# Gates applied to the result rows inside the expert tiles, and the second choice added by accumulating transfers

## The chip, the cores and the metric

One core of a Trainium2 chip (trn2). The metric is the device time of one execution in microseconds (us). The profile shows one execution instruction by instruction. Engines: PE = TensorE, DVE = VectorE, ACT = ScalarE, POOL = GpSimd, SP = SyncE.

## What is computed

The input is 64 images of 64 channels and 16x16 pixels. A layernorm over channels feeds two quantised 3x3 convolutions with batchnorm; their output and the residuals give x. Each of the 16384 pixels is then a token of 64 features, which goes through a mixture of 8 experts, two of them chosen per token:

```python
logits = flat @ router_w.T
topk_probs, topk_idx = top_k(softmax(logits), 2)
topk_probs = topk_probs / (sum(topk_probs) + 1e-09)      # the two gates of a token
h  = silu(flat @ w1[e].T) * (flat @ w3[e].T)             # for expert e, 682 hidden units
y  = h @ w2[e].T
out = gate_first * y_first + gate_second * y_second       # per token
result = x + out
```

The kernel computes only the two chosen experts of each token, not all eight.

## The kernel before

**Norm, conv.** Stripes of 512 pixels (16 of them, two image halves side by side on 128 partitions), handled in 8 pairs of stripes. In the norm stage GpSimd adds the normalised stripe onto x with an accumulating transfer, SBUF to SBUF, 256 KB each (L530, `accum_op=ALU.add`, 16 of them).

**Routing (L950 to L1015, 8 steps, one per pair of stripes).** A step normalises the token rows, computes the logits minus their maximum (`lg`, L981), finds first and second choice, asks TensorE for running positions (L1323, L1326), and turns them into slots (L1002 to L1008). VectorE is one in-order queue here: after L1008 of a step comes L972 of the next. In between it also adds the second convolution onto x (L942, which waits for TensorE's L1273) and quantises for the next convolution (L906, L911). ScalarE takes the square root (L675), the affine of the quantiser (L649), copies of turned expert weights (L685 to L690), x copies (L668) and squares (L671). The steps 0, 6 and 7 are written out, 1 to 5 are a loop. A row is ROW = C + 2 floats: 64 features, the token number (column C) and the number of the first choice (column C + 1). GpSimd writes the rows to the regions of their experts in HBM with indirect transfers (L551, two per 128 tokens, 256 in all).

After the last step ScalarE takes the exponentials of all logits at once (L701, L702) and loads the table of Silu (L703). VectorE makes the map of tiles (L1031 to L1075).

**Expert tiles (L325 to L343).** 68 tiles of up to 512 rows (the last 12 hold two half tiles of 256 rows with two experts). Per tile: SP loads rows and weights; `split` (L1103) makes from each row the place of its result, namely the token number, plus 16384 when the tile's expert is not the first choice; TensorE does L1387 (up) and L1402 (down), ScalarE Silu (L709), VectorE the product (L1126, L1130); then the result is turned into rows, copied out of PSUM by VectorE (L1142), and written to HBM by indirect transfers of GpSimd (L561, 4 per tile, 270 in all). So the HBM tensor `result_rows` holds first all first choices, then all second choices, neither scaled by its gate. GpSimd's order is written out: 100 rows scatters, then 4.5 of them per tile between the scatters of results.

**Final stage (L481 to L496, L577 to L581, L743 to L750, L1170 to L1193, L1425 to L1432).** When all results are written (L482), SP fetches 8 pairs, for each pair the first and the second choice (L486, 16 transfers of 512 KB). VectorE computes the gates of all tokens at once (L1172 to L1178). ScalarE scales the first choices (L748, 16 instructions of 128x64 per pair, each with its gate per partition), GpSimd scales the second choices (L581, one 128x1024 product per pair), VectorE adds both (L1190), TensorE turns the sum (L1430), VectorE adds it onto x (L1185), SP stores (L494, two transfers of 256 KB per pair). All 16 stores stand in SP's queue behind the 16 fetches.

Of the kernel before, what the change touches and what calls it, by code (L numbers as in the profile page):

```python
# [28 lines left out]
def conv_moe_kernel(nc, x, gamma1, beta1, w1, gamma2, beta2, w2, pat, router_w, ew1, ew2, ew3, out):  # L29
# [4 lines left out]
    S = 512  # L34
# [8 lines left out]
    ROW = C + 2  # L43
# [29 lines left out]
    with ExitStack() as ctx:  # L73
# [3 lines left out]
        def sem(name):  # L77
            return ctx.enter_context(nc.semaphore(name))
# [19 lines left out]
        silu_first = sb("silu_first", [128, 1])  # L98
# [36 lines left out]
        lg = sb("logits", [128, NS, GH, E])  # L135
        top2 = sb("second_minus_first", [128, NS, GH])
# [11 lines left out]
        gate = sb("gates", [128, 2, NS, GH])  # L148
        gsum = sb("gate_sum", [128, NS, GH])
# [42 lines left out]
        second = [carve(4) for u in range(2)]  # L192
        ysb = [carve(TH) for u in range(2)]
# [7 lines left out]
        yk = [[t[:, p * GP * C:(p + 1) * GP * C] for p in range(NP)] for t in (yb, cb)]  # L201
# [82 lines left out]
        gate_rdy = sem("gates_ready")  # L284
        g0_rdy = sem("gated_first_ready")
        g2_rdy = sem("gated_second_ready")
        g1_rdy = sem("gated_sum_ready")
# [72 lines left out]

        def gate_of(k, p):
            return gate[:, k, 2 * p:2 * p + 2, :].rearrange("p a g -> p (a g)").unsqueeze(2).broadcast_to([128, GP, C])
# [5 lines left out]
        def _(sp):  # L368
# [115 lines left out]
            for p in range(NP):  # L484
                for k in range(2):
                    sp.dma_start(yk[k][p].rearrange("q (i n) -> q i n", i=2),  # L486
                                 yout[p * 4 * S + k * TOK:(p + 1) * 4 * S + k * TOK, :]
                                 .rearrange("(i q g) c -> q i (g c)", i=2, g=GH)).then_inc(yk_in[p], 16)
# [10 lines left out]
        def _(pool):  # L499
# [75 lines left out]


            pool.wait_ge(gate_rdy, 1)  # L577
            for p in range(NP):
                pool.wait_ge(yk_in[p], 32)
                y = yk[1][p].rearrange("p (g c) -> p g c", g=GP)  # L580
                nc.gpsimd.tensor_tensor(y, y, gate_of(1, p), ALU.mult).then_inc(g2_rdy, 1)  # L581

        @block.scalar
        def _(act):
# [79 lines left out]
            def squares(p):  # L664
                for u in range(2):
                    s = 2 * p + u
                    act.wait_ge(x1_rdy, s + 3)
                    nc.scalar.activation(stripe(xb, s), x1[u][:], ACT.Copy).then_inc(x1_kept, 1)  # L668
                for u in range(2):
                    act.wait_ge(rT_rdy, 2 * p + u + 1)  # L670
                    nc.scalar.activation(sq[:, u, :], rT_ps[u][:], ACT.Square).then_inc(rs_rdy, 1)  # L671

            def route(p, first=False, last=0):
                act.wait_ge(rsd_rdy, 2 * p + 1)
                nc.scalar.activation(st[:, 1, :], st[:, 0, :], ACT.Sqrt).then_inc(rsd_rdy, 1)  # L675
                if not last:
                    for u in range(2):
                        affine(1, 2 * p + 4 + u, u)

                if not first:  # L680
                    wait_apart(act, w_out, 32 * p)
                for b in range(2):
                    n = min(512, WST - 512 * b)
                    act.wait_ge(wt_ps, 3 * p + b + 1)
                    nc.scalar.activation(wstk[:, 512 * b:512 * b + n], w_bank(b)[:, 0:n],  # L685
                                         ACT.Copy).then_inc(wt_sb, 1)
                act.wait_ge(wt_ps, 3 * p + 3)
                nc.scalar.activation(w2s[:, 0:HT, :].rearrange("p k c -> p (k c)"), w_bank(2)[:, 0:HT * C],
                                     ACT.Copy)
                nc.scalar.activation(w2s[0:HR, HT, :], w_bank(2)[0:HR, HT * C:KT * C],  # L690
                                     ACT.Copy).then_inc(wt_sb, 1)
                if last != 1:
                    squares(p + 1)

            for s in range(4):
                affine(1, s, s % 2)
            squares(0)
            pairs(act, route)

            act.wait_ge(ex_go, 1)  # L700
            nc.scalar.activation(lg[:], lg[:], ACT.Exp).then_inc(ex_rdy, 1)  # L701
            nc.scalar.activation(top2[:], top2[:], ACT.Exp).then_inc(ex_rdy, 1)  # L702
            nc.scalar.activation(silu_first[:], half_col[:, 0:1], ACT.Silu)  # L703
# [49 lines left out]
        def _(dve):  # L753
# [195 lines left out]

            def route(p, first=False, last=0):  # L950
                c = r_chain.begin(p, 20)
                wideof = lambda a, n: a.unsqueeze(2).broadcast_to([128, a.shape[1], n])
                rows_p = of_pair(rows_all, p)
                lgs, m2 = of_pair(lg, p), of_pair(top2, p)

                def norm_rows(u):
# [33 lines left out]
                  lambda: V.tensor_scalar(token[:], token[:], float(4 * S), None, ALU.add))  # L990
# [33 lines left out]
            V.memset(mm[:], 0.0).then_inc(ex_go, 1)  # L1024
# [78 lines left out]
            def split(j, u, two=0):  # L1103
                c = d_chain.begin(j, 1)
# [65 lines left out]
            g0, g1 = gate[:, 0], gate[:, 1]  # L1170
            dve.wait_ge(ex_rdy, 2)
            one(V.tensor_reduce(gsum[:], lg[:], AX.X, ALU.add))  # L1172
            one(V.reciprocal(g0, gsum[:]))
            one(V.tensor_tensor(g1, top2[:], g0, ALU.mult))
            one(V.scalar_tensor_tensor(gsum[:], g0, 1e-9, g1, ALU.add, ALU.add))
            one(V.reciprocal(gsum[:], gsum[:]))
            for k in range(2):
                ins = V.tensor_tensor(gate[:, k], gate[:, k], gsum[:], ALU.mult)  # L1178
            ins.then_inc(gate_rdy, 1)

# [6 lines left out]
            for p in range(NP):  # L1187
                dve.wait_ge(g2_rdy, p + 1)
                dve.wait_ge(g0_rdy, p + 1)
                V.tensor_tensor(yk[0][p], yk[0][p], yk[1][p], ALU.add).then_inc(g1_rdy, 1)  # L1190
                if p:
                    add(p - 1)
            add(NP - 1)  # L1193

        @block.tensor
        def _(pe):
# [228 lines left out]
            for p in range(NP):  # L1425
                pe.wait_ge(g1_rdy, p + 1)
                pe.wait_ge(o_rdy, 2 * p + 2)
                for u in range(2):
                    for g in range(G):
                        ins = nc.tensor.transpose(fin_ps[p % 2][u][:, 128 * g:128 * g + 128],  # L1430
                                                  yk[0][p][:, S * u + 128 * g:S * u + 128 * g + 128], ident[:])
                    ins.then_inc(fin_rdy, 1)  # L1432
# [23 lines left out]
```

## Time and profile before

| | us |
|---|---|
| median of 3 runs | 852.25 |
| lowest, highest | 847.70, 852.38 |
| the profiled execution, its device time | 846.57 |
| its span (first to last instruction or transfer) | 844.6 |
| routing, from L942 of step 0 to the first up matmul | 104.7 to 225.7 |
| expert tiles | 225.7 to 791.5 |
| last result scatters, until all have landed | to 800.1 |
| final stage | 800.1 to 844.6 |

The span is 2.0 us shorter than that execution's own time, and that execution was 5.7 us below the median of the runs.

How to read rows: in a timeline row, the first number is the start, the second the duration, in brackets stands the idle time of the engine before and what ended it. PE is the matmul, SPq a transfer issue of SP. In a chain row there are start, length and the piece of work that held up the end.

### The profile page before, as it was taken

Reading aid. Unit: us, or ns where it says so; the run is one execution under the profiler, and the core shown is the slowest. Engines: PE = TensorE matmul, PEld = TensorE weight load, DVE = VectorE, ACT = ScalarE, POOL = GpSimd, SP = SyncE. Lnnn points to the kernel's source line nnn. Section 1 sums busy time; section 2 is a strip of 40 time slices with the busy share of each in tenths; the row PEclk is TensorE's granted clock in tenths of the full one; section 3 lists DMA queues with packets and bytes.
Section 4 is the critical chain, followed back from the end, with each engine's and each line's share of the span. In section 5 each row is a group of like instructions: output and inputs, shape, how many; then the busy total and the mean of one; then the engine's idle time right before and its main releaser. Section 6 shows DMA issues by size and latency. Waiting matters only on the chain.

```text
span 844.6 us, 17550 instructions
## 1 busy us (share of the span) xinstructions
PE 749.0 (89%) x4875; PEld 430.8 (51%) x4875; DVE 553.6 (66%) x1326; ACT 491.9 (58%) x1127; POOL 557.2 (66%) x572
## 2 busy tenths in 40 slices
PE   5959688985499999999999999999999999999534
PEld 3734266664154555545454554545454557777323
DVE  5977578788466565666666565666676666666455
ACT  5836444333266666666666666666666566666285
POOL 3520027777777777777777777777777777777561
PEclk9959889897599999999999999999999999999855
DMA  8760023343344434343343434343334356656096
GB/s 199 133 111 0 0 62 102 112 135 108 103 120 122 127 108 126 110 117 113 112 113 112 121 104 127 114 112 113 112 113 111 113 158 180 191 168 181 26 387 195
DMA packets 84226, 104.98 MB, mean 124 GB/s; under 512 B 27061, under 2 KB 57966, under 8 KB 84176
## 3 DMA queue, kind: packets, MB, share of 16 engines
q1 hardware_dynamic: 65040, 83.17, 34.8%
q0 software_dynamic: 19136, 21.28, 9.3%
q14 instruction: 35, 0.29, 0.1%
q8 instruction: 15, 0.25, 0.1%
HBM read 73.62 MB, written 27.02 MB: 119 GB/s over the span
## 4 chain that ended last, share of the span: by engine, by line
PE 79%; DVE 9%; ACT 5%; issue 4%; DMA 1%; POOL 1%; DVEq 0%; SPq 0%; ACTq 0%; POOLq 0%
PE bank L1387 40%; PE bank L1402 21%; PE bank L1273 7%; ACT y_and_rows L748 4%; PE bank L1368 3%; PE bank L1360 2%; PE bank L1213 2%; PE bank L1218 1%; PE bank L1287 1%; PE bank L1294 1%; PE bank L1229 1%; DVE stats L972 1%; DMA conv_all<-result_rows 1%; DVE y_and_rows L959 0%; DMA w<-expert_w 0%
## 5 line engine op out<-in xcount | busy, mean ns | idle before, releaser
L551 POOL DMA_INDIRECT expert_rows<-y_and_rows,slot_all x256 | 249.4, 974 | 143.8 <-issue 77.2
L1126 DVE TENSOR_TENSOR conv_all<-conv_all,bank 128x512 f32<-128x512 f32 x340 | 233.7, 687 | 165.1 <-ACT conv_all L709 163.6
L1387 PE MATMUL bank<-xT,w 64*128 64x512 f32 (+1 forms) x1608 | 326.4, 536 | 1.8 <-DMA w<-expert_w 1.7
L709 ACT ACTIVATE conv_all<-bank 128x512 f32<-128x512 f32 x340 | 203.0, 597 | 118.3 <-PE bank L1387 118.0
L1387 PEld LDWEIGHTS bank<-xT,w 64*128 64x128 f32 x1608 | 144.9, 187 | 172.1 <-DVE conv_all L1126 85.4
L561 POOL DMA_INDIRECT result_rows<-conv_all,dest_all x142 | 140.1, 986 | 46.7 <-issue 41.8
L1402 PE MATMUL bank<-conv_all,w 128*64 128x256 f32 x1240 | 161.7, 384 | 1.2 <-DVE tile_map L1098 1.2
L1402 PEld LDWEIGHTS bank<-conv_all,w 128*64 128x64 f32 x1240 | 91.1, 136 | 51.6 <-issue 12.6
L720 ACT ACTIVATE xT<-bank 64x256 f32<-64x256 f32 x272 | 102.8, 378 | 14.1 <-PE bank L1360 11.7
L1273 PE MATMUL bank<-quant_padded,conv_w_blocks 128*128 128x512 bf16 x288 | 73.8, 418 | 8.7 <-issue 4.4
L727 ACT ACTIVATE conv_all<-bank 128x256 f32<-128x256 f32 x68 | 26.0, 383 | 86.0 <-PE bank L1402 86.0
L561 POOL DMA_INDIRECT result_rows<-result_rows,dest_all x64 | 63.2, 987 | 19.5 <-issue 19.2
L561 POOL DMA_INDIRECT result_rows<-squares,dest_all x64 | 63.0, 985 | 19.5 <-issue 19.2
L1273 PEld LDWEIGHTS bank<-quant_padded,conv_w_blocks 128*128 128x128 bf16 x288 | 29.7, 106 | 49.2 <-issue 15.4
L1130 DVE TENSOR_TENSOR rstd_wide<-conv_all,bank 42x256 f32<-42x256 f32 x136 | 52.0, 422 | 2.1
L1430 PE MATMUL bank<-ident,y_and_rows 128*128 128x128 f32 x64 | 15.7, 427 | 30.9 <-DVE y_and_rows L1190 30.9
L1402 PE MATMUL bank<-rstd_wide,w 128*64 128x256 f32 x248 | 40.9, 379 | 0.0
L748 ACT ACTIVATE y_and_rows<-y_and_rows,gates 128x64 f32<-128x64 f32 x128 | 30.7, 337 | 13.2 <-DMA conv_all<-result_rows 13.2
L1360 PE MATMUL bank<-ident,conv_all 128*128 128x128 f32 x136 | 26.3, 276 | 5.1 <-DVE conv_all L1117 5.1
L1368 PE MATMUL bank<-ident,conv_all 128*128 128x128 f32 x136 | 29.8, 301 | 0.5 <-ACT conv_all L727 0.5
L1430 PEld LDWEIGHTS bank<-ident,y_and_rows 128*128 128x128 f32 x64 | 12.6, 224 | 34.0 <-DVE y_and_rows L1190 34.0
L530 POOL DMA_DIRECT2D x_all<-y_and_rows x16 | 15.9, 1173 | 20.4 <-DVE y_and_rows L849 20.4
(248 smaller groups left out, 844.7 us busy)
## 6 DMA issues: line engine op xcount, KB each, us to landing
w<-expert_w SPq DMA_DIRECT2D x68, 384.0 KB
w<-expert_w SPq DMA_DIRECT2D x68, 192.0 KB
conv_all<-expert_rows SPq DMA_DIRECT2D x56, 132.0 KB
x_all<-in_x SPq DMA_DIRECT2D x16, 256.0 KB, 4.1
x_all<-y_and_rows POOLq DMA_DIRECT2D x16, 256.0 KB, 4.8
expert_rows<-y_and_rows,slot_all POOLq DMA_INDIRECT x256
y_and_rows<-result_rows SPq DMA_DIRECT2D x8, 512.0 KB, 9.8
conv_all<-result_rows SPq DMA_DIRECT2D x8, 512.0 KB, 10.6
```

Source lines behind the costliest of these rows:

```text
L551: nc.gpsimd.indirect_dma_start(xs, bass.IndirectOffsetOnAxis(ap=slot_all[:, s, k * GH + g:k * GH + g + 1], axis=0), rows_all[:, s, g, :], ...
L561: nc.gpsimd.indirect_dma_start(yout, bass.IndirectOffsetOnAxis(ap=dest_all[:, j, g:g + 1], axis=0), yrow[j % RING][:, g, :], None, bounds_ ...
L709: nc.scalar.activation(sbuf[k % 3], h1_ps[k % 3][:], ACT.Silu).then_inc(silu_rdy, 1)
L720: ins = nc.scalar.activation(xT[u][C * h:C * h + C, TH * t:TH * t + TH], turn_ps[C * t:C * t + C, 0:TH], ACT.Copy)
L748: ins = nc.scalar.activation(y[:, g, :], y[:, g, :], ACT.Copy, scale=gate[:, 0, 2 * p + g // GH, g % GH:g % GH + 1])
L1126: V.tensor_tensor(hbuf[k], sbuf[k % 3], h3_ps[k % 3][:], ALU.mult).then_inc(mul_rdy, 1)
L1130: ins = V.tensor_tensor(hbuf[k][0:HR, rows_], sbuf[k % 3][0:HR, rows_], ps[k % 3][TAIL3:TAIL3 + HR, rows_], ALU.mult)
L1273: ins = mm(conv_ps[u][:], wblk[:, l, t, :], qpad[u][:, :, ky:ky + H, kx:kx + W], start=t == 0, stop=t == TAPS - 1)
L1360: ins = nc.tensor.transpose(turn_ps[:, 128 * q:128 * q + 128], pairs_x[u][:, q, :], ident[:])
L1368: ins = nc.tensor.transpose(turn_ps[:, TH + 128 * q:TH + 128 * q + 128], ysb[u][:, 128 * q:128 * q + 128], ident[:])
L1387: ins = mm(ps[k % 3][:, rows_], w[half, cols], xT[u][half, rows_], start=True, stop=True)
L1402: ins = mm(y_ps[C * e:C * e + C, 0:TH], w2buf[e * two][u][:, i, :], hbuf[i][:, TH * e:TH * e + TH], start=i == 0, stop=i == KT - 1)
```

## The change

What it does:

- A row gets two columns more (ROW = C + 4): the gate of the first choice, and the difference "second gate minus first gate".
- These are computed in every routing step by a new function `gates` (5 VectorE instructions on 128x128 and 128x16), ahead of the wait for positions. The exponentials are taken on ScalarE in every step (`exps`). Two one-column activations per step (`load_table`) load the table of Exp behind the square root, and that of Sqrt behind the squares. The x copies (`keep_x1`) are split off from the squares.
- In the tiles, `split` computes the gate of each row (two VectorE instructions of 128x4 more), and L1142 becomes a product with that gate instead of a copy.
- In the final stage SP fetches only the first choices (8 transfers of 512 KB). GpSimd waits for each and issues an accumulating transfer that adds the second choices from HBM onto them in SBUF. TensorE waits for that. L748, L581, L1190, and L1172 to L1178 are gone.

```diff
-    ROW = C + 2
+    ROW = C + 4
...
             for p in range(NP):
-                for k in range(2):
-                    sp.dma_start(yk[k][p].rearrange("q (i n) -> q i n", i=2),
-                                 yout[p * 4 * S + k * TOK:(p + 1) * 4 * S + k * TOK, :]
-                                 .rearrange("(i q g) c -> q i (g c)", i=2, g=GH)).then_inc(yk_in[p], 16)
+                sp.dma_start(results(p), chosen_rows(0, p)).then_inc(yk_in[p], 16)
...
-            pool.wait_ge(gate_rdy, 1)
             for p in range(NP):
-                pool.wait_ge(yk_in[p], 32)
-                y = yk[1][p].rearrange("p (g c) -> p g c", g=GP)
-                nc.gpsimd.tensor_tensor(y, y, gate_of(1, p), ALU.mult).then_inc(g2_rdy, 1)
+                pool.wait_ge(yk_in[p], 16)
+                nc.gpsimd.dma_start(results(p), chosen_rows(1, p), accum_op=ALU.add).then_inc(ysum_in[p], 16)
...
+            def load_table(f):
+                k = (ACT.Sqrt, ACT.Exp, ACT.Silu).index(f)
+                nc.scalar.activation(table_first[:, k:k + 1], half_col[:, 0:1], f)
...
+            def exps(p):
+                act.wait_ge(ex_go, p + 1)
+                nc.scalar.activation(lg[:], lg[:], ACT.Exp)
+                nc.scalar.activation(top2[:], top2[:], ACT.Exp).then_inc(ex_rdy, 1)
...
                 nc.scalar.activation(st[:, 1, :], st[:, 0, :], ACT.Sqrt).then_inc(rsd_rdy, 1)
+                load_table(ACT.Exp)
...
+                if first:
+                    exps(p)
+                if last != 1:
+                    keep_x1(p + 1)
+                if not first:
+                    exps(p)
                 if last != 1:
                     squares(p + 1)
+                    load_table(ACT.Sqrt)
...
-            act.wait_ge(ex_go, 1)
-            nc.scalar.activation(lg[:], lg[:], ACT.Exp).then_inc(ex_rdy, 1)
-            nc.scalar.activation(top2[:], top2[:], ACT.Exp).then_inc(ex_rdy, 1)
...
-            act.wait_ge(gate_rdy, 1)
-            for p in range(NP):
-                act.wait_ge(yk_in[p], 32)
-                y = yk[0][p].rearrange("p (g c) -> p g c", g=GP)
-                for g in range(GP):
-                    ins = nc.scalar.activation(y[:, g, :], y[:, g, :], ACT.Copy,
-                                               scale=gate[:, 0, 2 * p + g // GH, g % GH:g % GH + 1])
-                ins.then_inc(g0_rdy, 1)
...
+            def gates(p, c, rows_p):
+                total, below = gsum[:, 0], gsum[:, 1]
+                first_gate, change = rows_p[:, :, C + 2], rows_p[:, :, C + 3]
+                dve.wait_ge(ex_rdy, p + 1)
+                c(V.tensor_reduce(total, lg[:], AX.X, ALU.add))
+                c(V.scalar_tensor_tensor(below, total, 1e-9, top2[:], ALU.mult, ALU.add))
+                c(V.tensor_scalar(below, below, 1.0, None, ALU.add))
+                c(V.reciprocal(first_gate, below))
+                V.scalar_tensor_tensor(change, top2[:], -1.0, first_gate, ALU.add, ALU.mult)
...
-                  lambda: V.tensor_scalar(token[:], token[:], float(4 * S), None, ALU.add))
+                  lambda: V.tensor_scalar(token[:], token[:], float(4 * S), None, ALU.add).then_inc(ex_go, 1))
...
+                gates(p, c, rows_p)
                 dve.wait_ge(pos_rdy, p + 1)
...
                     ins = V.tensor_scalar(second[u][:, n * i:n * i + n], xrow[u][:, n * i:n * i + n, C + 1],
-                                          expert_of[:, two, at], float(TOK), ALU.not_equal, ALU.mult)
+                                          expert_of[:, two, at], None, ALU.not_equal)
                 c(ins)
-                V.tensor_tensor(dest_all[:, j, :], second[u][:], xrow[u][:, :, C], ALU.add)
+                c(V.tensor_tensor(gate_change[u], second[u], xrow[u][:, :, C + 3], ALU.mult),
+                  lambda: V.scalar_tensor_tensor(dest_all[:, j, :], second[u], float(TOK), xrow[u][:, :, C],
+                                                 ALU.mult, ALU.add))
+                V.tensor_tensor(gate_of_row[j % 4], gate_change[u], xrow[u][:, :, C + 2], ALU.add)
...
-                V.tensor_copy(yrow[r].rearrange("p (t q) c -> p q t c", t=2),
-                              turn_ps[:, TH:T].rearrange("p (q t c) -> p q t c", q=2, t=2)).then_inc(yr_sb, 1)
+                V.tensor_tensor(yrow[r].rearrange("p (t q) c -> p q t c", t=2),
+                                turn_ps[:, TH:T].rearrange("p (q t c) -> p q t c", q=2, t=2),
+                                gate_of_row[v].rearrange("p (t q) -> p q t", t=2).unsqueeze(3)
+                                .broadcast_to([128, 2, 2, C]), ALU.mult).then_inc(yr_sb, 1)
...
             for p in range(NP):
-                dve.wait_ge(g2_rdy, p + 1)
-                dve.wait_ge(g0_rdy, p + 1)
-                V.tensor_tensor(yk[0][p], yk[0][p], yk[1][p], ALU.add).then_inc(g1_rdy, 1)
-                if p:
-                    add(p - 1)
-            add(NP - 1)
+                add(p)
...
             for p in range(NP):
-                pe.wait_ge(g1_rdy, p + 1)
+                pe.wait_ge(ysum_in[p], 16)
                 pe.wait_ge(o_rdy, 2 * p + 2)
```

## Rows read from the trace of the kernel before

**Rows 1.** The page: busy time of the engines, and the chain by engine.
```profile
PE 749.0 (89%) x4875; PEld 430.8 (51%) x4875; DVE 553.6 (66%) x1326; ACT 491.9 (58%) x1127; POOL 557.2 (66%) x572
...
PE 79%; DVE 9%; ACT 5%; issue 4%; DMA 1%; POOL 1%; DVEq 0%; SPq 0%; ACTq 0%; POOLq 0%
```

**Rows 2.** The chain that ended last, in the final stage (start, length, what).
```profile
800.58 4.42 DMA conv_all<-result_rows
...
805.08 28.04 ACT y_and_rows L748 x117
...
835.84 1.24 DVE y_and_rows L1190
```

**Rows 3.** Timeline, routing steps on VectorE.
```profile
122.76 1.22 DVE L972 TENSOR_REDUCE stats<-squares 128x16 f32<-128x1024 f32 x1 [1.35 <-ACT squares L671]
...
139.23 0.25 DVE L825 RECIPROCAL stats<-stats 128x16 f32<-128x16 f32 x1 [0.28 <-ACT stats L675]
139.52 0.18 DVE L826 SCALAR_TENSOR_TENSOR stats<-stats 128x16 f32<-128x16 f32 x1
...
141.04 0.28 DVE L980 TENSOR_REDUCE route_max<-route_a 128x16 f32<-128x128 f32 x1
...
147.91 0.30 DVE L1002 TENSOR_TENSOR positions<-bank,base 128x136 f32<-128x136 f32 x1 [0.19 <-PE bank L1326]
...
157.25 0.69 DVE L942 SCALAR_TENSOR_TENSOR x<-bank,x_all 128x512 f32<-128x512 f32 x1 [1.46 <-PE bank L1273]
...
197.47 0.30 DVE L1002 TENSOR_TENSOR positions<-bank,base 128x136 f32<-128x136 f32 x1 [0.87 <-issue]
...
207.98 0.30 DVE L1002 TENSOR_TENSOR positions<-bank,base 128x136 f32<-128x136 f32 x1 [1.32 <-issue]
```

**Rows 4.** Timeline, ScalarE in two routing steps and behind the last one.
```profile
124.22 0.22 ACT L675 ACTIVATE stats<-stats 128x16 f32<-128x16 f32 x1 [1.50 <-DVE stats L973]
...
138.98 0.22 ACT L675 ACTIVATE stats<-stats 128x16 f32<-128x16 f32 x1 [3.72 <-DVE stats L973]
...
151.28 0.21 ACT L675 ACTIVATE stats<-stats 128x16 f32<-128x16 f32 x1 [5.22 <-DVE stats L973]
...
209.56 1.06 ACT L701 ACTIVATE logits<-logits 128x1024 f32<-128x1024 f32 x1 [3.21 <-DVE route_pref L1024]
...
210.83 1.28 ACT L703 ACT_TABLE_LOAD   x1
212.12 0.20 ACT L703 ACTIVATE silu_first<-half_col 128x1 f32<-128x1 f32 x1
```

**Rows 5.** Timeline, first tile and one later tile.
```profile
225.72 7.22 PE L1387 MATMUL bank<-xT,w 64*128 64x512 f32 x24 [1.68 <-DMA w<-expert_w]
...
656.79 0.17 DVE L1114 TENSOR_TENSOR dest_all<-conv_all 128x4 int32<-128x4 f32 x1
...
659.03 0.69 DVE L1126 TENSOR_TENSOR conv_all<-conv_all,bank 128x512 f32<-128x512 f32 x1 [1.88 <-ACT conv_all L709]
```

**Rows 6.** Timeline, the last scatter of results that GpSimd waits for.
```profile
791.49 0.98 POOL L561 DMA_INDIRECT result_rows<-conv_all,dest_all  x1 [2.98 <-DVE conv_all L1142]
```

**Rows 7.** Stretches: engines' busy time, then clock, DMA share, GB/s; accumulating transfers.
```profile
43.00:46.00 3.00, 2.01 (x18) 1.75 (x18) 2.66 (x8) 0.64 (x2) 0.86 (x1) 0.99 1.14 193
43.00:48.00 5.00, 3.65 (x30) 2.89 (x29) 4.62 (x13) 1.12 (x4) 1.72 (x2) 0.79 1.06 178
```

**Rows 8.** Stretches of the final stage: fetches, stores in a row, stores of one pair.
```profile
804.00:812.00 8.00, 0.77 (x4) 0.77 (x5) 2.07 (x1) 6.92 (x29) 4.91 (x3) 0.50 1.03 385
...
824.00:826.00 2.00, 0.50 (x3) 0.34 (x3) 1.61 (x2) 2.00 (x10) 0.97 (x1) 0.50 1.09 385
...
832.00:834.00 2.00, 0.70 (x4) 0.70 (x4) 1.98 (x3) 2.00 (x10) 0.00 (x0) 0.50 0.96 241
```

**Rows 9.** Timeline, end of the final stage: turn and addition of the last pair.
```profile
836.99 1.98 DVE L1185 TENSOR_TENSOR x_all<-x_all,bank 128x512 f32<-128x512 f32 x3
837.12 1.57 PEld L1430 LDWEIGHTS bank<-ident,y_and_rows 128*128 128x128 f32 x8 [2.25 <-DVE y_and_rows L1190]
```

More of the change, by code:

```diff
@@ L97, in conv_moe_kernel @@
         pad_rows = sb("pad_rows", [128, 2, ROW])
-        silu_first = sb("silu_first", [128, 1])
+        table_first = sb("table_first", [128, 3])
         xb = sb("x_all", [128, NS * S])
@@ L134, in conv_moe_kernel @@
         rwt = sb("router_T", [128, 2 * E])
-        lg = sb("logits", [128, NS, GH, E])
-        top2 = sb("second_minus_first", [128, NS, GH])
+        lg = sb("logits", [128, GP, E])
+        top2 = sb("second_minus_first", [128, GP])
+        gsum = sb("gate_sum", [128, 2, GP])
         ra = sb("route_a", [128, GP, E])
@@ L147, in conv_moe_kernel @@
         counts = bases[:, SNAPS[0] - 1:NS, :]
-        gate = sb("gates", [128, 2, NS, GH])
-        gsum = sb("gate_sum", [128, NS, GH])
         tm = sb("tile_map_work", [128, 8, LV, E])
@@ L192, in conv_moe_kernel @@
         second = [carve(4) for u in range(2)]
+        gate_change = [carve(4) for u in range(2)]
+        gate_of_row = [carve(4) for v in range(4)]
         ysb = [carve(TH) for u in range(2)]
@@ L199, in conv_moe_kernel, with results, chosen_rows @@
         xT = [sb(f"xT_{u}", [128, T]) for u in range(2)]
-        yk = [[t[:, p * GP * C:(p + 1) * GP * C] for p in range(NP)] for t in (yb, cb)]
+        yk = [yb[:, p * GP * C:(p + 1) * GP * C] for p in range(NP)]
+        def results(p):
+            return yk[p].rearrange("q (i n) -> q i n", i=2)
+        def chosen_rows(k, p):
+            return yout[p * 4 * S + k * TOK:(p + 1) * 4 * S + k * TOK, :].rearrange("(i q g) c -> q i (g c)", i=2, g=GH)
         x_in = [sem(f"x_in{u}") for u in range(2)]
@@ L283, in conv_moe_kernel @@
         yk_in = [sem(f"results_in{p}") for p in range(NP)]
[L284 to L287, printed above, removed]
+        ysum_in = [sem(f"result_sum_in{p}") for p in range(NP)]
         fin_rdy = sem("sum_turned")
@@ L359, in conv_moe_kernel @@
         fin_ps = [bank[0:2], bank[2:4]]
-        def gate_of(k, p):
-            return gate[:, k, 2 * p:2 * p + 2, :].rearrange("p a g -> p (a g)").unsqueeze(2).broadcast_to([128, GP, C])
         NSMALL = 2 + 1 + 1
@@ L662, in _, with keep_x1 @@
             act.wait_ge(aff_rdy, 2)
-            def squares(p):
+            def load_table(f):
+                k = (ACT.Sqrt, ACT.Exp, ACT.Silu).index(f)
+                nc.scalar.activation(table_first[:, k:k + 1], half_col[:, 0:1], f)
+            def keep_x1(p):
                 for u in range(2):
@@ L668, in squares @@
                     nc.scalar.activation(stripe(xb, s), x1[u][:], ACT.Copy).then_inc(x1_kept, 1)
+            def squares(p):
                 for u in range(2):
@@ L691, in route @@
                                      ACT.Copy).then_inc(wt_sb, 1)
+                if first:
[4 more added lines that the diff above has]
+                    exps(p)
                 if last != 1:
                     squares(p + 1)
+                    load_table(ACT.Sqrt)
             for s in range(4):
                 affine(1, s, s % 2)
+            keep_x1(0)
             squares(0)
             pairs(act, route)
-            act.wait_ge(ex_go, 1)
-            nc.scalar.activation(lg[:], lg[:], ACT.Exp).then_inc(ex_rdy, 1)
-            nc.scalar.activation(top2[:], top2[:], ACT.Exp).then_inc(ex_rdy, 1)
-            nc.scalar.activation(silu_first[:], half_col[:, 0:1], ACT.Silu)
+            load_table(ACT.Silu)
             def silu(j, k):
@@ L948, in of_pair @@
                 return v.rearrange("p a g e -> p (a g) e") if len(t.shape) == 4 else v.rearrange("p a g -> p (a g)")
+            def gates(p, c, rows_p):
[7 more added lines that the diff above has]
+                V.scalar_tensor_tensor(change, top2[:], -1.0, first_gate, ALU.add, ALU.mult)
             def route(p, first=False, last=0):
-                c = r_chain.begin(p, 20)
+                c = r_chain.begin(p, 24)
                 wideof = lambda a, n: a.unsqueeze(2).broadcast_to([128, a.shape[1], n])
                 rows_p = of_pair(rows_all, p)
-                lgs, m2 = of_pair(lg, p), of_pair(top2, p)
+                lgs, m2 = lg[:], top2[:]
                 def norm_rows(u):
@@ L1023, in _ @@
             pairs(dve, route)
-            V.memset(mm[:], 0.0).then_inc(ex_go, 1)
             tiles_of, begin, cnt, a, in_, tmp = (tm[:, k] for k in range(6))
@@ L1103, in split @@
             def split(j, u, two=0):
-                c = d_chain.begin(j, 1)
+                c = d_chain.begin(j, 2)
                 dve.wait_ge(xr_in[0][u], (j - u) * 8 + 16)
@@ L1167, in _ @@
             rows_out(NT - 1, 3, (NT - 1) % RING)
[L1170 to L1179, printed above, removed]
             def add(p):
@@ L1430, in _ @@
                         ins = nc.tensor.transpose(fin_ps[p % 2][u][:, 128 * g:128 * g + 128],
-                                                  yk[0][p][:, S * u + 128 * g:S * u + 128 * g + 128], ident[:])
+                                                  yk[p][:, S * u + 128 * g:S * u + 128 * g + 128], ident[:])
                     ins.then_inc(fin_rdy, 1)
```

## The prediction

> **What bounds the kernel now.** I read the page first. TensorE is busy for 89% of the span and carries 79% of the chain that ended last; VectorE carries 9%, ScalarE 5% [rows 1]. The change adds nothing to TensorE, so the long tile part can only be hit through its neighbours. ScalarE's share is one line, and the chain shows where it stands: in the final stage the second fetch lands at 805.0, then ScalarE scales the first choices without a break for 28.0 us (30.4 us with its last pair), and only behind it come the last sum, the turn, the addition and the store [rows 2]. So the final stage, 800.1 to 844.6, is paced by ScalarE, with the transfers close behind it: in its first part they move 385 GB/s at a share of 1.03, as full as they get here [rows 8]. Routing is the second place that the change touches. There VectorE's queue goes from one step straight into the next, with holes of 0.2 us; its only long hole inside a step is a wait for the convolution, and that does not occur in every step [rows 3].
>
> **The change, part by part.** All sums are made against the profiled execution (span 844.6, its own time 846.57).
>
> *Routing, VectorE.* `gates` has five instructions. The reduction is that of L980, 0.28, next start 0.04 later. The two small ones are like L826, 0.18 and 0.03. The reciprocal is L825's: 139.23 to the next start at 139.52. Behind the fifth nobody waits, so only its issue counts, 0.1 [rows 3]. Sum: 0.32 + 2 x 0.21 + 0.29 + 0.1 = 1.1 us per step. It stands ahead of the wait for positions, so what VectorE idled there is saved: 0.19 in the steps 2 to 5 (one of four rows shown), 0.87 in step 6, 1.32 in step 7 [rows 3]. In step 1 I count no hole. What the steps pay:
> - step 0: 1.1, and some 0.3 because VectorE has nothing left to do when it comes to the exponentials (ScalarE took 1.06 for 128x1024 and 0.20 for one column, so about 0.3 for 128x128 and 0.2 for 128x16 [rows 4]): 1.4;
> - step 1: 1.1;
> - step 2: 0.9, but the step behind it waits 1.46 for the convolution at 157.25 [rows 3]. TensorE begins that convolution behind the positions, whose input is ready ahead of `gates`, so it does not move. The wait swallows the 0.9: 0;
> - steps 3, 4, 5: 0.9 each, 2.7;
> - step 6: 0.25; step 7: 0.
>
> Together 5.5 us. From below this is 1.4, if every loop step has slack like the one behind step 2; from above 8 x 1.4 = 11.
>
> *Routing, ScalarE.* Each step adds two table loads at 1.28 with a 0.20 activation each, and 0.5 of exponentials: 3.5 us [rows 4]. Before its square root ScalarE idles 3.7 and 5.2 us in two successive steps [rows 4], enough for the Sqrt load and the exponentials, which stand between squares and the next root. The Exp load pushes the affines by 1.5, but VectorE takes these up several instructions later. I take 0. Tightest is step 1, where VectorE's reduction starts on the squares at 122.76 and the root follows at 124.22 [rows 3, 4]: 1.46 us for a load of 1.48.
>
> The Trainium skill ("ScalarE: Activation LUTs", section "What ACT_TABLE_LOAD costs") puts a drain of some 1.4 us on top of the load, 2.66 us per switch. The trace disagrees: the load at 210.83 takes 1.28 and the next activation starts at 212.12, 0.01 behind it [rows 4]. By that rule the root of step 1 would be 1.4 us late and the total 9.2 instead of 7.8; I go by the row.
>
> *Tiles.* `split` gets two instructions of 128x4 (0.17 each, L1114), with their spacing 0.4 us; the product in place of the copy I take as equal. VectorE then idles 1.88 us before the next L1126 [rows 5], which hides it; without that cover it would be 68 x 0.4 = 27 us, spread over all tiles. In the first tile there is nothing to hide behind except the weights, which TensorE waits for until 225.7 [rows 5], and the rows are ready at about the same time: 0.3. Rows of 272 instead of 264 bytes cost nothing that I can see: GpSimd's queue is bound by instructions. GpSimd had 2.98 us to spare ahead of its last group [rows 6], and the shift of routing gives it more, so it does not set the end.
>
> *Final stage.* The 30.7 us of ScalarE, GpSimd's products and the sums leave. What is late next is the transfers. There are three parts of 4.19 MB (8 x 512 KB each): the fetch of first choices, the accumulation, the stores. The fetch runs at 385 GB/s [rows 8]: 10.9 us. The accumulation has no row with HBM as its source; the nearest are the accumulating transfers in the norm stage, SBUF to SBUF: 193 and 178 GB/s at a share of 1.14 and 1.06 [rows 7], about half the plain rate. I take the middle, 186 GB/s: 22.5 us. From below it could move at the plain 385, 10.9 us. Stores in a row run at 385 GB/s, 10.9 us; those of one pair alone at 241, which would be 17.4 [rows 8]. I take the former, since the stores will have a backlog and will run beside accumulations. Sum: 44.3 us. All three share the same transfer engines, so they add up, however they alternate. The stream starts at 802.3 at the latest: two transfers of 512 KB had landed by 805.0 [rows 2], and 1.05 MB at 385 GB/s take 2.7. End: 802.3 + 44.3 = 846.6 against 844.6, +2.0. Turn and addition of a pair take 2.0 and 1.3 us [rows 9] against 5.5 us of transfers per pair, and hide. GpSimd's wait for a fetch holds up nothing on its queue but the next accumulation; two or more fetches are ahead by then. From below: with accumulation at the plain rate 32.7 us, -9.6. From above: slow stores, +8.5.
>
> *Sum:* 5.5 + 0.3 + 2.0 = +7.8. The profiled execution would take 854.4. It lies 5.7 under the median of the runs; put on the median 852.25 this is 860.
>
> **The rivals.**
>
> *A, not slower: the addition is free.* The accumulating transfers move at the plain rate. Place: the final stage; price -9.6 there, so the total is -9.6 + 5.8 = -3.8: 848.4. It decides from about 280 GB/s on: there 4.19 MB take 15 us, 7.5 less than in my sum, and the total is about 0. Against it: 178 to 193 GB/s in the only rows there are [rows 7]. For it: these had SBUF on both sides, ours have HBM. In the Trainium skill, "Collectives: The Full Stack", section "Stop ④ — SDMA + CCE: where bytes move and the add happens", the add rides along free of charge; its section on the bandwidth ceiling gives such transfers half the rate because of two source reads, and the trace agrees with the latter.
>
> *B, slower still: the stores lie bare at the end.* The accumulations come last in the shared engines and each pair's stores run alone at 241 GB/s: +8.5 in the final stage, total 5.8 + 8.5 = +14.3: 866.5. For it: a store can't start before its accumulation, turn and addition. Against it: the first accumulation lands near 810, and from then on stores have work ready.
>
> *C, routing hides it.* Each loop step waits for the convolution as the one behind step 2 does: 1.4 + 0.3 + 2.0 = +3.7: 856. For it: where VectorE is late, TensorE idles and its clock falls, so convolutions get longer. Against it: that wait is missing in most steps.
>
> **How the numbers follow.** Forecast 0.55, B 0.18, C 0.15, A 0.12. About 1% (8.5 us) is what a measurement of this kernel can tell from no change. The forecast's own range is +4 to +12, a little more than half of it below the limit: 0.27 same, 0.28 slower. B is slower, C same, A 0.07 same and 0.05 faster. That gives faster 0.05, same 0.49, slower 0.46. The range leaves out the better half of A and the far end of B: 851 to 868.
>
> **What would show it.** Right: eight steps of routing, five of them about 1 us longer, and the first up matmul near 231.5; the tile part equal in length to 0.5 us; in the final stage a share of 1 or more without gaps to the end, accumulations landing every 3 to 4.5 us, and 185 GB/s where accumulation runs alone. Wrong: the square root on ScalarE late in many steps (then the tables cost), idle TensorE in the tiles before down matmuls (then VectorE's additions cost), or gaps in the transfers during the final stage (then it is a chain of latencies, not the rate).

## The result, and the profile after

The changed kernel takes 858.88 us (median of 4 runs, 856.54 to 859.25); the kernel before took 849.98 beside it (4 runs, 844.06 to 852.38). The ratio is 1.0104, with a 95% interval of 1.0066 to 1.0143: 0.7 to 1.4% slower. The forecast was 860.0, +7.8 us. The profiled execution took 858.63 us, with a span of 856.9 against 844.6.

The page of the changed kernel: busy time, and the chain by engine.

```profile
PE 755.7 (88%) x4875; PEld 436.9 (51%) x4875; DVE 559.2 (65%) x1486; ACT 483.6 (56%) x1042; POOL 550.5 (64%) x572
...
PE 77%; DVE 11%; DMA 4%; issue 4%; ACT 1%; POOL 1%; SPq 1%; DVEq 0%; POOLq 0%
```

Against [rows 1] ScalarE's 5% of the chain have become 1%, DMA has gone from 1 to 4%, VectorE from 9 to 11%. Both halves of the change show here: a final stage that ScalarE paced is now paced by transfers, and in the routing VectorE carries more. Stage by stage (engines' busy time and instructions, then granted clock, DMA share, GB/s), the changed kernel:

```profile
0.00:62.90 62.90, 44.42 (x249) 32.10 (x250) 45.65 (x128) 34.70 (x60) 24.80 (x38) 0.85 0.75 149
62.90:105.20 42.30, 35.56 (x146) 14.68 (x146) 26.97 (x64) 21.20 (x34) 0.00 (x0) 0.90 0.00 0
105.20:236.00 130.80, 95.88 (x640) 69.58 (x640) 102.81 (x361) 67.90 (x138) 84.48 (x86) 0.79 0.32 94
236.00:801.00 565.00, 563.69 (x3776) 307.80 (x3776) 372.31 (x918) 359.41 (x811) 425.71 (x436) 1.00 0.43 126
801.00:809.60 8.60, 0.44 (x2) 0.20 (x2) 0.42 (x1) 0.38 (x1) 5.88 (x6) 0.77 0.02 1
809.60:856.90 47.30, 15.75 (x64) 12.55 (x64) 11.00 (x16) 0.00 (x0) 9.59 (x8) 0.50 1.02 266
```

The kernel before had 60.2, 41.0, 124.5, 565.8, 8.6 and 44.5 us. So of the 12.3 us of span, 6.3 lie in the routing (from its first convolution to the first up matmul), 2.8 in the final stage, -0.8 in the tiles, and 4.0 in the first two stages, which the change doesn't touch.

Those 4.0 us are a matter of the execution, not of the kernel. In the eleven profiles of this study the first routing convolution comes either near 101.3 us (seven, the kernel before among them) or near 105 us (four, the changed kernel among them); one and the same program gave 104.8 once and 101.2 once. The difference begins in the first 20 us. The stretch from 10 to 20 us, first of the kernel before, then of the changed one:

```profile
10.00:20.00 10.00, 10.00 (x51) 6.39 (x50) 4.53 (x16) 9.33 (x17) 0.08 (x1) 1.00 0.95 220
```
```profile
10.00:20.00 10.00, 10.00 (x31) 5.05 (x30) 4.36 (x15) 7.50 (x13) 0.00 (x0) 0.86 0.92 217
```

TensorE is busy throughout in both, but at a granted clock of 1.00 in one and 0.86 in the other: it comes to the same group of matmuls (conv_all with half_col) at 17.85 and at 20.47 us. Below, an execution is called early or late by this, and stages are compared between executions of one kind where there are two. That leaves +8.3 us here that the change could have made, against +7.8 forecast. No profile shows the kernel before in a late execution, so these 8.3 still compare a late one with an early one; from early executions alone (below) it is 5.7 in the routing, 0.6 in the tiles and 2.5 in the final stage, together 8.8.

**Routing.** The gates in step 0 of the changed kernel, on VectorE:

```profile
122.00 0.29 DVE L954 TENSOR_REDUCE gate_sum<-logits 128x16 f32<-128x128 f32 x1
...
123.03 0.19 DVE L958 SCALAR_TENSOR_TENSOR y_and_rows<-second_minus_first,y_and_rows 128x16 f32<-128x16 f32 x1
123.13 0.29 DVE L1013 TENSOR_TENSOR positions<-bank,base 128x136 f32<-128x136 f32 x1
```

and in a step of the loop:

```profile
140.24 0.28 DVE L954 TENSOR_REDUCE gate_sum<-logits 128x16 f32<-128x128 f32 x1
140.55 0.17 DVE L955 SCALAR_TENSOR_TENSOR gate_sum<-gate_sum,second_minus_first 128x16 f32<-128x16 f32 x1
140.76 0.38 DVE L956 TENSOR_SCALAR gate_sum<-gate_sum 128x16 f32<-128x16 f32 x1
141.28 0.26 DVE L957 RECIPROCAL y_and_rows<-gate_sum 128x16 f32 x1
141.68 0.19 DVE L958 SCALAR_TENSOR_TENSOR y_and_rows<-second_minus_first,y_and_rows 128x16 f32 x1
141.78 0.29 DVE L1013 TENSOR_TENSOR positions<-bank,base 128x136 f32<-128x136 f32 x1
```

Step 0 pays 122.00 to 123.13, the 1.1 us forecast for the five instructions. This step of the loop pays 1.54: the same five stand farther apart wherever one of them writes the rows (the reciprocal starts 0.52 after the instruction before it, not 0.20). In the five loop steps, and in no other, VectorE's queue has a register instruction of 0.057 us ahead of each of the two that write the rows (L957, L958). No wait for positions is left behind them, where [rows 3] had 0.19.

**Final stage.** From the timeline of the changed kernel:

```profile
809.64 4.18 SPq L486 DMA_DIRECT2D y_and_rows<-result_rows  x8
...
823.54 1.97 PE L1429 MATMUL bank<-ident,y_and_rows 128*128 128x128 f32 x8 [21.64 <-DMA y_and_rows<-result_rows]
826.26 26.77 SPq L492 DMA_DIRECT2D out<-x_all  x16
...
834.37 1.97 PE L1429 MATMUL bank<-ident,y_and_rows 128*128 128x128 f32 x8 [1.43 <-DMA y_and_rows<-result_rows]
837.77 1.97 PE L1429 MATMUL bank<-ident,y_and_rows 128*128 128x128 f32 x8 [1.44 <-DMA y_and_rows<-result_rows]
...
849.06 1.97 PE L1429 MATMUL bank<-ident,y_and_rows 128*128 128x128 f32 x8 [1.44 <-DMA y_and_rows<-result_rows]
```

TensorE waits for the accumulation of every pair: the pairs come 3.4 to 4.5 us apart, and from 826 on stores run between them. Stretches of it:

```profile
812.00:814.00 2.00, 0.00 (x0) 0.00 (x0) 0.00 (x0) 0.00 (x0) 0.20 (x1) 0.50 1.03 387
...
832.00:846.00 14.00, 7.19 (x31) 5.59 (x30) 5.50 (x8) 0.00 (x0) 0.00 (x0) 0.50 1.11 231
846.00:854.00 8.00, 3.58 (x16) 2.78 (x14) 2.75 (x4) 0.00 (x0) 0.00 (x0) 0.50 1.09 352
...
850.00:854.00 4.00, 1.02 (x5) 0.62 (x3) 1.37 (x2) 0.00 (x0) 0.00 (x0) 0.50 1.09 382
...
811.80:855.00 43.20, 15.75 (x64) 12.55 (x64) 11.00 (x16) 0.00 (x0) 9.59 (x8) 0.50 1.09 285
```

The fetch alone moves 387 GB/s at a share of 1.03. With accumulations and stores mixed the engines are no less full (1.11), but move 231. From 850 on, with the last accumulation landed at 849.0, stores alone move 382. From 811.8 to 855.0 the engines stay full, so the stage ends when the bytes are through.

### The profile page after: what moved, and what is told of

Its sections match the earlier page's. It is cut to its first block, busy times and chain, and to the rows that moved or that the text cites. A ratio compares the mean times of both kernels' runs of the same rounds, so it can differ in the third digit from the quotient of the medians.

```text
span 856.9 us, 17627 instructions
## 1 busy us (share of the span) xinstructions
PE 755.7 (88%) x4875; PEld 436.9 (51%) x4875; DVE 559.2 (65%) x1486; ACT 483.6 (56%) x1042; POOL 550.5 (64%) x572
## 4 chain that ended last, share of the span: by engine, by line
PE 77%; DVE 11%; DMA 4%; issue 4%; ACT 1%; POOL 1%; SPq 1%; DVEq 0%; POOLq 0%
PE bank L1386 39%; PE bank L1401 21%; PE bank L1272 6%; DMA y_and_rows<-result_rows 4%; PE bank L1367 3%; PE bank L1212 2%; PE bank L1359 2%; PE bank L1217 1%; DVE stats L982 1%; PE bank L1228 1%; PE bank L1286 1%; PE bank L1293 1%; DVE y_and_rows L969 1%; DMA w<-expert_w 0%; POOL result_rows L559 0%
## 5 line engine op out<-in xcount | busy, mean ns | idle before, releaser
L1189 DVE TENSOR_TENSOR x_all<-x_all,bank 128x512 f32<-128x512 f32 x16 | 11.0, 688 | 38.4 <-PE bank L1429 38.4
```

## The experiments

Each kernel is an edit of the changed kernel, except where the one before is named. Where no ratio is given, it is one execution; the kernel before took 846.59 us (span 844.8) beside the first four.

**The final stage alone, on the kernel before** (as in the change's diff, without its gates):

> The kernel before with the new final stage alone: fetches of first choices, accumulating transfers of second choices, no gates anywhere (the scaling by gates is left out). Theory (accumulations move at about 186 GB/s on engines shared with fetch and stores): final stage 47.3 us as in the changed kernel, against 44.5 before, routing as before (124.5 us), so about +3 us over the kernel before. Rival (the final stage grew through something in the rows or tiles, or by chance): 44.5 or less.

849.23 us; routing 101.42 to 225.93, 124.5 us as before; final stage 800.4 to 847.4, 47.0 us, +2.5. Timed beside the kernel before:

> The kernel before with the new final stage alone (left out: the scaling by the gates), timed. Theory (the final stage's transfers cost 2 to 3 us, the routing's VectorE instructions the rest): ratio 1.003, between 1.001 and 1.005. Rival (the final stage carries most of the loss, as accumulations last and stores bare behind them): ratio 1.008 or more.

Ratio 1.0017, interval 0.9987 to 1.0047. That excludes 1.008, so this half does not carry most of the loss; by itself it can't be told from no change. The size, 2.5 to 2.8 us, comes from the profiles.

**No gate instructions** (five VectorE instructions per step out, table loads and exponentials stay):

```diff
-                gates(p, c, rows_p)
+                dve.wait_ge(ex_rdy, p + 1)
```

> The changed kernel without the five VectorE instructions of gates in each routing step (the gate columns hold other numbers); ScalarE's table loads and exponentials stay, and VectorE still waits for them. Theory (VectorE's queue sets the steps): routing goes from 130.8 back to 125 to 126 us. Rival (ScalarE's loads set them): it stays within 2 us of 130.8.

849.34 us, routing 125.7. In an early execution the gates cost 130.2 (from a run below) less 125.7, 4.5 us, and the rest of the routing's edits 1.2 over the kernel before.

**No tables** (exponentials replaced by copies, no table loads; the five VectorE instructions stay):

```diff
-                nc.scalar.activation(lg[:], lg[:], ACT.Exp)
+                nc.scalar.activation(lg[:], lg[:], ACT.Copy)
...
-                load_table(ACT.Exp)
...
-                    load_table(ACT.Sqrt)
```

> The changed kernel with copies in place of the exponentials and without the two table loads per step (gates are then wrong numbers of the same shape); VectorE's five instructions stay. Theory (VectorE's queue): routing stays at 130 to 131 us, at most 1 us shorter. Rival (ScalarE's loads): it falls to 126 or less.

859.53 us, routing 131.2, in a late execution like that of the changed kernel with 130.8. Taking the table loads away gives nothing back that shows; late executions with the same routing spread by 1.5 us (130.8 in the changed kernel, 132.3 in the kernel without the add, below).

**One part of the final stage after the other** (accumulations behind all fetches, stores behind all accumulations):

```diff
             for p in range(NP):
                 pool.wait_ge(yk_in[p], 16)
+            for p in range(NP):
                 nc.gpsimd.dma_start(results(p), chosen_rows(1, p), accum_op=ALU.add).then_inc(ysum_in[p], 16)
...
             for p in range(NP):
+                sp.wait_ge(ysum_in[p], 16)
+            for p in range(NP):
                 sp.wait_ge(o_rdy, 2 * p + 6)
```

> The changed kernel, but GpSimd issues the accumulations only when all eight fetches have landed, and SP issues stores only when all accumulations have. So each of the three parts runs alone. Theory: fetches 11 us at 385 GB/s, accumulations 22 to 23 us at about 186 GB/s, stores 11 us, final stage 47 + some 5 us of seams. Rival (free addition, the rest being latency): accumulations run at 300 GB/s or more and take 14 us or less.

865.38 us, with a final stage of 56.6, 4.6 more than expected. Its use is the rate of each part by itself: fetches, accumulations, stores.

```profile
808.00:818.00 10.00, 0.00 (x0) 0.00 (x0) 0.00 (x0) 0.00 (x0) 0.00 (x0) 0.50 1.00 359
...
832.00:844.00 12.00, 9.17 (x39) 7.58 (x40) 5.81 (x10) 0.00 (x0) 0.00 (x0) 0.50 1.12 203
...
846.00:862.00 16.00, 1.44 (x7) 1.04 (x5) 1.38 (x2) 0.00 (x0) 0.00 (x0) 0.50 0.87 250
```

Accumulation from HBM by itself moves 203 GB/s with the engines full: at this rate 4.19 MB take 20.7 us. Stores move 250 here, and with a share of 0.87 they don't fill the engines: SP issues them 0.91 us apart (median) and they land 3.9 us later, so there is hardly a backlog. In the changed kernel, where they land 10.3 us after their issue, stores alone moved 382.

**The same transfers without the add:**

```diff
-                nc.gpsimd.dma_start(results(p), chosen_rows(1, p), accum_op=ALU.add).then_inc(ysum_in[p], 16)
+                nc.gpsimd.dma_start(results(p), chosen_rows(1, p)).then_inc(ysum_in[p], 16)
```

> The changed kernel with one word taken out: GpSimd's eight transfers of the final stage write the second choices over the first instead of adding them (left out: the addition of the two choices). Queue, waits, order and bytes stay. Theory (the adding transfer itself moves its bytes at about half the rate): the second choices land at the rate of plain fetches, the final stage falls from 47.3 us to about 34 (three plain transfers of 4.19 MB at 385 GB/s, 32.7 us, and the ends of the chain), and the time falls by 12 to 13 us against the changed kernel, to some 0.996 to 0.999 of the kernel before. Rival (the order of the transfers: each second transfer waits for its first, on GpSimd's queue): the final stage stays at 45 us or more, ratio about 1.008.

Ratio 0.9974 (0.9942 to 1.0006), median 847.25 against 849.8. The final stage, 812.0 to 848.6, takes 36.6 us. Two stretches of it:

```profile
814.00:824.00 10.00, 0.77 (x4) 0.77 (x5) 0.00 (x0) 0.00 (x0) 3.69 (x5) 0.50 1.04 386
824.00:836.00 12.00, 8.42 (x46) 6.51 (x44) 7.98 (x12) 0.00 (x0) 2.17 (x3) 0.78 1.04 387
```

Queue, order, waits and bytes are those of the changed kernel; without the add the same engines at about the same share (1.04 against 1.11) move 387 instead of 231 GB/s, and 10.7 us of the stage are gone. One thing more changed: GpSimd's eight transfers went in 1152 packets instead of 2176. But the fetch, in 2176 packets for as many bytes, moves 387 too, so the number of packets is not the price. So it is the adding transfer that costs, not the order, though the stage stayed 2.6 us longer than expected.

**VectorE adds, plain transfers** (gates in the rows as in the change; both choices fetched on SP, eight sums of 128x1024 on VectorE):

```diff
-                sp.dma_start(results(p), chosen_rows(0, p)).then_inc(yk_in[p], 16)
+                for k in range(2):
+                    sp.dma_start(results(k, p), chosen_rows(k, p)).then_inc(yk_in[p], 16)
...
+                dve.wait_ge(yk_in[p], 32)
+                V.tensor_tensor(yk[0][p], yk[0][p], yk[1][p], ALU.add).then_inc(ysum_rdy, 1)
```

> The changed kernel with its gates in the rows and its gated tiles, but with the final stage fetching both choices plainly (sixteen transfers of 512 KB on the SP queue) and VectorE adding them in eight tensor_tensor, no accumulating transfer. Theory: the two halves of the change have opposite signs once the adding transfers are gone: 32.7 us of plain transfers and the ends of the chain make a final stage of 34 to 37 us against 44.5 before, -8 to -10 us, while the routing keeps its +5.5 to +6.3 us; together 2 to 5 us under the kernel before, ratio about 0.996 (0.994 to 0.999). Rival (the final stage is bound by the chain from fetch over the sum, TensorE and VectorE to the store, not by the rate of the transfers): final stage 43 us or more and a ratio of 1.005 or more.

Ratio 0.9962 (0.9934 to 0.9990), median 844.56 against 849.8. This profile is of an early execution, so it can be laid beside the kernel before stage by stage:

```profile
60.30:101.50 41.20, 34.35 (x146) 14.45 (x147) 27.09 (x65) 21.26 (x34) 0.00 (x0) 0.91 0.00 0
101.50:231.70 130.20, 93.32 (x640) 68.67 (x640) 103.41 (x361) 68.26 (x138) 84.56 (x86) 0.81 0.32 95
231.70:798.10 566.40, 565.11 (x3776) 308.32 (x3776) 372.29 (x918) 359.40 (x811) 425.04 (x436) 0.99 0.44 126
...
806.70:842.10 35.40, 15.74 (x64) 12.54 (x64) 19.55 (x24) 0.00 (x0) 0.00 (x0) 0.50 0.99 356
```

Routing +5.7 us, tiles +0.6, final stage -9.1. The kernel with the gates in the rows is faster than the one before when the add stays on VectorE: the sum of 8.5 us that it then has busy in this stage (19.55 against 11.00) is hidden behind the transfers.

**The gates on ScalarE as well:** the change of gate is the tanh of half the difference of the two largest logits, the first gate 0.5 less half of it.

```diff
-                nc.scalar.activation(lg[:], lg[:], ACT.Exp)
-                nc.scalar.activation(top2[:], top2[:], ACT.Exp).then_inc(ex_rdy, 1)
+                nc.scalar.activation(gchange[:], top2[:], ACT.Tanh, scale=0.5).then_inc(gc_rdy, 1)
+                act.wait_ge(gc_rdy, p + 1)
+                nc.scalar.activation(rows_p[:, :, C + 3], gchange[:], ACT.Copy)
+                nc.scalar.activation(rows_p[:, :, C + 2], gchange[:], ACT.Copy, bias=0.5, scale=-0.5).then_inc(ex_rdy, 1)
...
-                gates(p, c, rows_p)
+                dve.wait_ge(ex_rdy, p + 1)
```

> As the run before it, and the two gates are made on ScalarE: the change of gate is tanh of half the difference of the two largest logits, the first gate 0.5 less half of that, both written into the rows by ScalarE, with no gate instruction on VectorE (the 1e-9 in the denominator of the gates is left out, which changes them by less than their rounding). Theory (the routing's price is VectorE's five instructions in its queue, not the table loads on ScalarE): the routing falls back to 125 to 126 us, the final stage is 34 to 37 us, and the time is 7 to 10 us under the kernel before, ratio 0.988 to 0.992. Rival (ScalarE's added work delays the copies that TensorE waits for, so the price moves there): the routing stays at 129 us or more and the ratio at 0.995 or more.

Ratio 0.9921 (0.9889 to 0.9953), median 843.79, lowest 837.04: faster than the kernel before; its interval overlaps that of the run before it. But its profile showed a routing of 128.9 us, between what theory and rival expected. That execution was a late one, so the same kernel ran once more:

> The kernel with gates on ScalarE once more, for one look, because its first profile was of an execution whose first convolution came at 104.8 us and whose routing steps 0 and 1 (15.0 and 16.1 us) ran at the low TensorE clock. Theory (clock of that execution, not the change): if the first convolution comes at about 101.5 us, the routing takes 125 to 127 us and steps 0 and 1 take 13.5 and 14.8; if it comes at 105 us again, step 0 takes about 15 us also here. Rival (ScalarE's added work stretches the steps whatever the execution): routing at 128.5 us or more with an early first convolution.

837.4 us, an early execution, the first convolution at 101.2. Routing and final stage of this one:

```profile
101.20:226.10 124.90, 92.87 (x640) 64.30 (x640) 94.41 (x321) 68.64 (x146) 81.22 (x83) 0.81 0.32 98
...
800.30:835.40 35.10, 15.74 (x64) 12.54 (x64) 19.54 (x24) 0.00 (x0) 0.00 (x0) 0.50 0.99 359
```

124.9 us of routing, 0.4 over the kernel before: in an early execution the gates cost nothing worth naming once VectorE doesn't make them. Step 0 took 13.9 us here (13.5 expected) and 15.0 in the late execution; step 1 took 16.0 and 16.1, not the 14.8 expected.

## Why the prediction was right, and where its terms were off

**Routing, +5.5 forecast; +5.7 in an early execution, +6.3 in the late one (against the kernel before in an early one).** The sum is right, its parts were not. What VectorE waited for in the routing, in the kernel before (in all, times, longest):

```profile
DVE x L942 <- PE bank L1273: 3.8, 3, 1.5
...
DVE positions L1002 <- issue: 2.2, 2, 1.3
DVE stats L972 <- ACT squares L671: 1.6, 2, 1.4
...
DVE positions L1002 <- PE bank L1326: 0.8, 4, 0.2
```

and in the early execution with the gates in the rows:

```profile
DVE stats L980 <- ACT squares L669: 2.7, 2, 2.4
...
DVE positions L1011 <- issue: 0.2, 1, 0.2
```

- *The size of an instruction group.* I took 1.1 us per step from rows of single instructions. Measured are 1.13 in step 0 and 1.40 to 1.54 in the loop's five steps, 1.2 and 1.4 in steps 6 and 7: 11.2 in all instead of 8.8. The rows I took them from hold no write at an address that the loop's counter sets.
- *The holes that it fills.* I named one convolution wait of 1.46 and the waits for positions. There were three convolution waits, 3.8 us, two of them in step 1, where I wrote that I "count no hole". With 3.0 of waits for positions that is 6.8, of which 0.2 remained: 6.6 saved. Step 1's two went in part because its convolution ran faster this time, 4.21 us instead of 5.46 (last section), and that no term of the sum had.
- *A new wait.* The squares that step 1 begins with come later: step 0 hands x to TensorE 1.2 us later, and TensorE idles 3.71 instead of 2.52 us before it (the granted clock over step 0 was 0.89 against 0.94). VectorE waits 2.7 instead of 1.6 us: +1.1.

11.2 - 6.6 + 1.1 = 5.7. Two terms mis-sized in opposite directions cancelled. By steps, in early executions, the lengths changed by +2.2, -0.9, +1.1, 0.0, +1.1, +1.5, +0.5 and +0.2, where I had 1.4, 1.1, 0, 0.9, 0.9, 0.9, 0.25 and 0. The wait that swallows stands in step 3, so it is step 3 whose length stays: it takes up the delay that step 2 brings, as forecast, and step 3's own gates follow it. The first up matmul came at 231.7 and 231.8 in the two early executions with this routing, near the 231.5 forecast.

Rival C saw the direction of the second error: more than one step has such a wait. But the gates were also dearer than I took them, so its 3.7 did not come about.

**ScalarE, 0 forecast.** With the gates on VectorE that held: no table loads, no gain. Step 1 of the changed kernel, which I called the tightest place:

```profile
129.91 1.28 ACT L660 ACT_TABLE_LOAD   x1
131.21 0.20 ACT L660 ACTIVATE table_first<-half_col 128x1 f32<-128x1 f32 x1
131.39 0.21 ACT L680 ACTIVATE stats<-stats 128x16 f32<-128x16 f32 x1
```

The load takes 1.28 and the next activation starts 0.02 behind it; the root starts at 131.39, when its input on VectorE (L983) is 0.04 old, so it comes in time. The Trainium skill ("ScalarE: Activation LUTs", section "What ACT_TABLE_LOAD costs") adds a drain of some 1.4 us to each switch. This trace shows none, and the total of 9.2 that followed from it is refuted by its own mechanism, since the root is not late. Without the gates the other edits of the routing cost 1.2 us (125.7 against 124.5), so they are not free by themselves. That the gates hide this is argued, not tried: the sum above reaches the measured 5.7 without it.

**Tiles, +0.3 forecast; +0.6 in an early execution, -0.8 in the late one.** VectorE's wait for Silu over all tiles, before and after:

```profile
DVE conv_all L1126 <- ACT conv_all L709: 163.6, 327, 3.5
```
```profile
DVE conv_all L1139 <- ACT conv_all L719: 150.8, 328, 3.5
```

The wait is 12.8 us shorter and VectorE's busy time in the tiles 12.8 longer (372.3 against 359.5): the new instructions lie wholly in idle time, as the step said. What differs lies in the first tile's 24 matmuls: 7.2 us before [rows 5], 6.5 in the late execution, 7.9 in the early one. Behind them the tiles take 558.5 us before and in the early execution alike. The 0.3 was a delay of VectorE in the first tile; what the runs show there is how long TensorE's matmuls took.

**Final stage, +2.0 forecast; +2.5 and +2.8 measured.** The mechanism is the one named: transfers on shared engines, a share above 1 to the end, pairs 3.4 to 4.5 us apart. Of its terms the fetch was right (387 GB/s against 385). So were the stores with a backlog (382 against 385). Accumulation was taken at 186 GB/s, the middle of two SBUF-to-SBUF rows [rows 7]; from HBM it moved 203 by itself, 20.7 us instead of 22.5. The sum would then be 42.5 us behind a start 2.2 us into the stage, 44.7; the stage took 47.3. The engines were full for 43.2 us, from 811.8 to 855.0, so 0.7 of the missing 2.6 us lie in the mixture of reads, adds and stores. The other 1.9 stand behind 855.0, with less than 0.1 MB left to move: the forecast ended the stage with its last full stretch. That accumulation was mis-sized in one direction and the end left out in the other brought +2.0 near the measured size is chance.

**Rival A** (the add is free) falls: its case, plain rate in the second transfers, is what taking the add out made, and it gives 0.9974 instead of 1.0104. Adding transfers moved 203 GB/s, plain ones 387. The Trainium skill ("Collectives: The Full Stack", section "The bandwidth ceiling: the fold count and why AG ≠ RS ≠ AR") gives reduce-scatter half the rate of a plain gather, because its add needs two source reads. The half rate agrees with 203 against 387; that a second read is the reason here, no run shows. **Rival B** was right that stores lie bare at the end: when the last accumulation has landed, at 849.0, 2.3 of their 4.19 MB are still to come. But they have a backlog and move 382 GB/s, not 241; the 250 are the serial kernel's.

**The forecast against the median.** 860.0 against 858.88. Part of the agreement is chance: the profiled execution of the kernel before was an early one, and I put the sum on the median of runs of both kinds. The medians differ by 8.9 us; with the stages that it can't touch taken out, the change costs 8.3 us of span, or 8.8 from early executions, against 7.8.

## What to carry to other kernels

An accumulating transfer saves an instruction, not bandwidth: where transfers already fill the engines, as in this final stage, a plain fetch and a sum on an engine with idle time was 12 us faster (0.9962 against 1.0104 of the kernel before; 35.4 against 47.3 us of final stage). Small instructions on an engine that works as one in-order queue are paid in full except for the waits that they fill, so list all waits of the stretch and measure the group in its loop, not instruction by instruction; if another engine has the slack, as ScalarE had here, move them there. Before reading a few microseconds from two profiles, compare the stages that the change can't touch.

## What the runs showed of the hardware

- The granted clock of TensorE in the first 20 us differs between executions, also of one program: from 10 to 20 us it was 1.00 in the seven early profiles and 0.83 to 0.89 in the four late ones. At 20 us the late one shown was 2.6 us behind, at the first routing convolution 4.0. What decides it was not found: TensorE was busy throughout that stretch in both.
- A later handover can move a low-clock stretch as well as lengthen one: in the early execution with gates step 0 ran at a granted clock of 0.89 instead of 0.94, but step 1 at 1.00 instead of 0.83: the convolution behind step 0 took 4.21 us instead of 5.46, and step 1 became 0.9 us shorter.
- Stores of 256 KB alone moved 250 GB/s at a share of 0.87 where SP issued them one by one (serial kernel), and 382 at 1.09 where they had a backlog (end of the changed kernel). In the kernel with plain transfers fetches and stores together moved 382 to 387.
- In a loop, two small VectorE instructions that write at an address set by the loop's counter each had a register instruction of 0.057 us in front, and the group of five took 1.40 to 1.54 us instead of 1.13.
